# Edge sums with the selection matrix as TensorE's weights, then a copy and two transposes

## The diff under test

The sums of a group are `S^T rows`: the selection matrix stands as weights and 256 columns of rows move past it, one matmul a tile instead of two. The result lies with pairs on the partitions, so ScalarE copies it to SBUF (`act_sums`, into four buffers `Y` in memory that was unused there), TensorE turns it by two transposes into the other half of the same bank (`pe_turn`), and VectorE's add takes it from there. For the hot tiles the high and the low part of x lie side by side, so one matmul of 512 columns takes the place of two of 256; ScalarE copies the high sum, and VectorE adds the low one to it.

```diff
-HOT_COPY = {tile - 4: j for j, tile in enumerate(HOT_TILES)}
+HOT_COPY = {tile - 5: j for j, tile in enumerate(HOT_TILES)}
...
+        Y = [v[:, 256 * i:256 * i + 256].bitcast(F32) for v in (di, ei) for i in range(2)]
...
@@ dve_add
-            e.wait_ge(s_sum, l * T + min(T, TA * w + TA))
-            e.tensor_tensor(o, o, bank[2 + wg % 3][:, 0:256].rearrange("p (q c) -> p q c", c=16), ALU.add).then_inc(s_za, 1)
+            e.wait_ge(s_turn, wg + 1)
+            e.tensor_tensor(o, o, bank[2 + wg % 3][:, D:2 * D].rearrange("p (q c) -> p q c", c=16), ALU.add).then_inc(s_za, 1)
...
@@ pe_hot
-                for part in range(2):
-                    side = xh[0:PB, j, :] if part == 0 else x_part(x_low, j, j + 1)[:, 0, :]
-                    mm = e.matmul(bank[5][:, 0:D], hot[0:PB, j, :], side, start=(j + part == 0), stop=(j == JB - 1 and part == 1))
+                k = [h for h, (first, end) in enumerate(X_HOMES) if first <= j < end][0]
+                sides = x_split[k][0:PB, j - X_HOMES[k][0], :, :].rearrange("p b f -> p (b f)")
+                mm = e.matmul(bank[5][:, :], hot[0:PB, j, :], sides, start=(j == 0), stop=(j == JB - 1))
...
+        def dve_hot_add(e, q):
+            e.wait_ge(s_hcopy, q + 1)
+            e.tensor_tensor(GH[:, q % 2, :], bank[5][:, D:2 * D], GH[:, q % 2, :], ALU.add).then_inc(s_hrow, 1)
...
@@ act_layer, at each tile t
+                if t >= TA and t % TA == 0 and t <= T:
+                    act_sums(e, l, t // TA - 1)
...
@@ pe_sums_of
-            for c in range(2):
-                if ahead:
-                    e.matmul(bank[2 + wg % 3][:, c * 128:(c + 1) * 128], h1w[:, (NW - 1) % 2, c * 128:(c + 1) * 128], Cs[:, w % 2, :],
-                             start=True, stop=False)
-                for i in range(TA):
...
-                    mm = e.matmul(bank[2 + wg % 3][:, c * 128:(c + 1) * 128], rows,
-                                  S[0:k, n % NSS, :], start=(i == 0 and not ahead), stop=(i == TA - 1))
-                    if c == 1:
-                        mm.then_inc(s_sum, 1)
+            if ahead:
+                e.matmul(bank[2 + wg % 3][:, 0:D], Cs[:, w % 2, :], h1w[:, (NW - 1) % 2, :], start=True, stop=False)
+            for i in range(TA):
...
+                e.matmul(bank[2 + wg % 3][:, 0:D], S[0:k, n % NSS, :], rows, start=(i == 0 and not ahead),
+                         stop=(i == TA - 1)).then_inc(s_sum, 1)
+
+        def act_sums(e, l, w):
+
+            wg = l * NA + w
+            e.wait_ge(s_sum, l * T + min(T, TA * w + TA))
+            if wg > 3:
+                e.wait_ge(s_turn, wg - 3)
+            e.copy(Y[wg % 4], bank[2 + wg % 3][:, 0:D]).then_inc(s_whole, 1)
+
+        def pe_turn(e, l, w):
+
+            wg = l * NA + w
+            e.wait_ge(s_whole, wg + 1)
             for c in range(2):
...
+                mm = e.transpose(bank[2 + wg % 3][:, D + c * 128:D + (c + 1) * 128], Y[wg % 4][:, c * 128:(c + 1) * 128], idn[:, :])
+            mm.then_inc(s_turn, 1)
...
@@ pe_layer, at each tile t
                 if t < T:
                     pe_sums_of(e, l, t)
+                if t >= 4 and t % TA == 1 and t - 2 < T:
+                    pe_turn(e, l, (t - 4) // TA)
```

More of the change, by code:

```diff
@@ L171 @@
 HOT_SUM = {tile - 9 + i: (j, i) for j, tile in enumerate(HOT_TILES) for i in range(4)}
-HOT_COPY = {tile - 4: j for j, tile in enumerate(HOT_TILES)}
-X_PARTS = ((0, 6), (6, 12), (12, 17), (17, 20))
-X_HOMES = ((0, 12), (12, 17), (17, 20))
+HOT_COPY = {tile - 5: j for j, tile in enumerate(HOT_TILES)}
+X_PARTS = ((0, 8), (8, 16), (16, 18), (18, 20))
+X_HOMES = ((0, 16), (16, 18), (18, 20))
 X_LOAD = {185 + 6 * i: i for i in range(4)}
@@ L272, in program @@
         bas = [bas0, bas1]
-        x_raw = [lay(RX, ((JB, D), F32), ((12, D), F32))[1], lay(RX, ((48, D), F32), ((5, D), F32))[1],
-                 RY[:, 18240:18240 + 3 * D].rearrange("p (j f) -> p j f", f=D)]
+        x_room = [lay(RX, ((16, 2, D), F32))[0], lay(RX, ((24, 2, D), F32), ((2, 2, D), F32))[1],
+                  RY[:, 18240:18240 + 4 * D].rearrange("p (j b f) -> p j b f", b=2, f=D)]
+        x_raw = [v[:, :, 1, :] for v in x_room]
         _, _, hot_at, hot_src, hot_ramp, GH = lay(
@@ L293, in program @@
         with ExitStack() as inner:
-            xh = inner.enter_context(nc.sbuf_tensor("xh", [128, JB, D], F32R))
-            xl0 = inner.enter_context(nc.sbuf_tensor("xl0", [128, 12, D], F32R))
+            xs0 = inner.enter_context(nc.sbuf_tensor("xs0", [128, 16, 2, D], F32R))
             inner.enter_context(nc.sbuf_tensor("kept_W1", [128, 4096], F32))
[L297 to L300, removed]
+            xs1 = inner.enter_context(nc.sbuf_tensor("xs1", [128, 2, 2, D], F32R))
+            inner.enter_context(nc.sbuf_tensor("kept_RY", [128, 18736], F32))
+            xs2 = inner.enter_context(nc.sbuf_tensor("xs2", [128, 2, 2, D], F32R))
+        x_split = [xs0, xs1, xs2]
+        x_high, x_low = [v[:, :, 0, :] for v in x_split], [v[:, :, 1, :] for v in x_split]
         Dg = [D8[:, 0, :], D8[:, 1, :], D8c]
@@ L358, in program @@
                                     "y", "bn", "sq", "gather", "xd", "md"))
+        s_hcopy, s_whole, s_turn = k_cp, k_row, k_st
         s_xin, s_xhi, s_xlo, s_hat, s_hsrc, s_hone, s_hsum, s_hrow = [k_own, k_y, k_bn, k_sq], k_ix, k_rows, [k_prod, k_mm], k_z, k_x, k_tr, k_ht
@@ L684, in act_high @@
             e.wait_ge(s_xin[i], 16)
-            e.copy(xh[0:PB, a:b, :], x_part(x_raw, a, b)).then_inc(s_xhi, 1)
+            e.copy(x_part(x_high, a, b), x_part(x_raw, a, b)).then_inc(s_xhi, 1)
         def dve_low_x(e, i):
@@ L689, in dve_low_x @@
             e.wait_ge(s_xhi, i + 1)
-            e.tensor_tensor(x_part(x_low, a, b), x_part(x_raw, a, b), xh[0:PB, a:b, :].bitcast(F32), ALU.subtract).then_inc(s_xlo, 1)
+            e.tensor_tensor(x_part(x_low, a, b), x_part(x_raw, a, b), x_part(x_high, a, b).bitcast(F32), ALU.subtract).then_inc(s_xlo, 1)
         def sp_hot(e, q):
@@ L730, in act_hot @@
             e.wait_ge(s_hsum, q + 1)
-            e.copy(GH[:, q % 2, :], bank[5][:, 0:D]).then_inc(s_hrow, 1)
+            e.copy(GH[:, q % 2, :], bank[5][:, 0:D]).then_inc(s_hcopy, 1)
+        def dve_hot_add(e, q):
+            e.wait_ge(s_hcopy, q + 1)
+            e.tensor_tensor(GH[:, q % 2, :], bank[5][:, D:2 * D], GH[:, q % 2, :], ALU.add).then_inc(s_hrow, 1)
         def dve_fix_indices(e):
@@ L750, in dve_layer @@
                     dve_low_x(e, X_LOW[t])
+                if l == 0 and t + 3 in HOT_TILES:
+                    dve_hot_add(e, HOT_TILES.index(t + 3))
                 if l == 0 and t in HOT_MAKE:
@@ new lines, in pe_sums_of @@
+            if ahead:
+                e.matmul(bank[2 + wg % 3][:, 0:D], Cs[:, w % 2, :], h1w[:, (NW - 1) % 2, :], start=True, stop=False)
+            for i in range(TA):
+                n, k = l * T + t - TA + 1 + i, edge_rows(t - TA + 1 + i)
+                if n in PLACE:
+                    rows = G[0:k, PLACE[n] % NG, :]
+                    e.wait_ge(s_land[PLACE[n] % NG], 16 * (PLACE[n] // NG + 1))
+                else:
+                    q = HOT_TILES.index(n)
+                    rows = GH[0:k, q % 2, :]
+                    e.wait_ge(s_hrow, q + 1)
+                e.matmul(bank[2 + wg % 3][:, 0:D], S[0:k, n % NSS, :], rows, start=(i == 0 and not ahead),
+                         stop=(i == TA - 1)).then_inc(s_sum, 1)
```

## What the kernel has to compute

```python
for l in range(2):
    W = jnp.einsum('rb,bio->rio', coeff[l], basis[l])      # 8 relations, 256 x 256
    all_h = jnp.einsum('ni,rio->rno', h, W)
    msg = all_h[etype, src] * norm
    agg = jax.ops.segment_sum(msg, dst, num_segments=2500)
    h = agg + bias[l]                                       # relu after the first
x = layernorm(x + h)
...
x = layernorm(x + mean_layers(x))                           # three layers and two products
```

## Baseline

| what | value |
| --- | --- |
| profiled execution, its own time | 2258.97 us |
| its span in the profile | 2257.2 us |
| granted TensorE clock, mean | 0.897 of full speed |
| TensorE (PE) busy | 1804.9 us, 80% |
| TensorE weight loads (PEld) busy | 1530.2 us, 68%, beside PE |
| VectorE (DVE) busy | 1218.2 us, 54% |
| ScalarE (ACT) busy | 494.7 us, 22% |
| GpSimd (POOL) busy | 1277.3 us, 57% |
| chain that ended last | PE 66%, DVE 11%, issue 10%, another core or an unknown queue 9%, ACT 2% |

### Profiler output for the unedited kernel

The page is one execution under the profiler, slowest core; times in us unless marked ns, Lnnn a source line. Parts: engine busy times, 40 slices in busy tenths (PEclk is TensorE's granted clock), DMA queues, the critical chain, the costliest instruction groups (busy, mean ns, idle before and its releaser), DMA issues.

```text
span 2257.2 us, 33002 instructions
## 1 busy us (share of the span) xinstructions
PE 1804.9 (80%) x10363; PEld 1530.2 (68%) x10363; DVE 1218.2 (54%) x4065; ACT 494.7 (22%) x1040; POOL 1277.3 (57%) x1307
## 2 busy tenths in 40 slices
PE   5576777888888888776788778878977787999997
PEld 3565656776777777665677667666766676777775
DVE  7767756666666665545566664443444445322344
ACT  2001112111111112112122223344211111343322
POOL 6666667666667666556666666665666666100011
PEclk9789888999999989787889898998898988999999
DMA  7333353333333333333333334444333334130011
GB/s 233 94 96 99 104 145 98 97 102 97 93 99 103 96 96 100 90 99 101 112 101 112 110 108 135 127 127 130 102 101 106 103 102 111 35 99 9 1 37 47
DMA packets 148685, 223.18 MB, mean 99 GB/s; under 512 B 79261, under 2 KB 104508, under 8 KB 148508
## 3 DMA queue, kind: packets, MB, share of 16 engines
q0 software_dynamic: 61152, 166.68, 26.1%
q1 hardware_dynamic: 51260, 40.65, 6.1%
q10 hardware_dynamic: 36096, 13.70, 2.3%
HBM read 203.66 MB, written 17.27 MB: 98 GB/s over the span
## 4 chain that ended last, share of the span: by engine, by line
PE 66%; DVE 11%; issue 10%; another core or an unknown queue 9%; ACT 2%; DVEq 1%; ACTq 1%; DMA 0%; POOL 0%; POOLq 0%
PE bank L1155 23%; PE bank L997 13%; PE bank L1418 8%; PE bank L723 4%; PE bank L980 3%; PE bank L1047 3%; DVE RY L667 3%; PE bank L1384 2%; PE bank L1428 1%; DVE RY L659 1%; DVE hot L709 1%; PE bank L979 1%; PE bank L1026 1%; DVE RY L544 1%
## 5 line engine op out<-in xcount | busy, mean ns | idle before, releaser
L1155 PE MATMUL bank<-RY 128*128 128x128 f32 x5088 | 759.2, 298 | 114.1 <-issue 96.9
L1155 PEld LDWEIGHTS bank<-RY 128*128 128x128 f32 x5088 | 715.4, 213 | 163.1 <-issue 121.3
L388 POOL DMA_INDIRECT RY<-in_x,si x627 | 641.4, 1023 | 309.7 <-issue 161.0
L388 POOL DMA_INDIRECT RY<-H,si x630 | 598.4, 950 | 344.8 <-issue 147.1
L667 DVE TENSOR_SCALAR RY<-iot,c,wgt 128x128 f32<-128x128 f32 x1290 | 440.9, 351 | 548.2 <-PE bank L1155 295.9
L997 PE MATMUL bank<-RX,RY 128*128 128x256 f32 x704 | 199.2, 410 | 70.1 <-DVE RY L659 47.1
L826 ACT CAST RY<-bank 128x320 uint8<-128x320 f32 x215 | 91.2, 424 | 689.0 <-PE bank L980 365.5
L659 DVE TENSOR_TENSOR RY<-RY,bank 128x256 f32 x430 | 178.4, 415 | 66.7 <-PE bank L1155 25.5
L1418 PE MATMUL bank<-Ar,hs 125*128 125x500 f32 x800 | 203.9, 405 | 0.0
L545 DVE TENSOR_SCALAR RY<-iotN,bcol 128x320 bf16<-128x320 f16 x645 | 202.8, 314 | 0.0
L980 PE MATMUL bank<-RY 128*128 128x320 bf16 x645 | 186.6, 323 | 15.7 <-DVE RY L545 9.2
(11 more groups left out here) (160 smaller groups left out, 1737.2 us busy)
## 6 DMA issues: line engine op xcount, KB each, us to landing
RY<-H,si POOLq DMA_INDIRECT x630
RY<-in_x,si POOLq DMA_INDIRECT x627
Ad<-RY ACTq DMA_DIRECT2D x215, 40.0 KB
A<-Ad SPq DMA_DIRECT2D x22, 312.5 KB
D<-Ad SPq DMA_DIRECT2D x14, 305.2 KB
RX<-in_basis ACTq DMA_DIRECT2D x2, 2048.0 KB
AhG<-Ad SPq DMA_DIRECT2D x6, 610.4 KB
H<-RY SPq DMA_DIRECT2D x23, 128.0 KB
```

What stands on the lines that cost most here:

```text
L388: e.indirect_dma_start(G[0:k, slot, :], None, table, bass.IndirectOffsetOnAxis(ap=index[0:k, t:t + 1], axis=0)).then_inc(s_land[slot], 16)
L1155: mm = e.matmul(bank[2 + wg % 3][:, c * 128:(c + 1) * 128], rows, S[0:k, n % NSS, :], start=(i == 0 and not ahead), stop=(i == TA - 1))
```

## A guess before measuring

TensorE was taken to bound the kernel, GpSimd's indirect loads second. Of about 170 us more TensorE work (200 us transposes, less 20 and 7), 45 us lands on the path: 2263 + 45 = 2308 us, between 2235 and 2375.

## On the chip

Change in run time: +1.4%.

The changed kernel takes 2294.9 us (median of eight runs, 2287.2 to 2307.0) where the kernel before takes 2263.9 us: the ratio is 1.0141, with a 95% interval of 1.0119 to 1.0163. That is 31 us more.

The account below looks back on a forecast made before the run.

Parts of the forecast that it names:

- TensorE sets the pace.: Where the change acts, TensorE is the limit: busy 80% of the span, 66% of the chain that ended last.
- The wide form saves 0.05 us a group, 20 us, and the hot tiles 7 us.: Edge sums: six 256-column instructions take 1.29 us against 1.34, 430 groups; hot tiles: about 1.1 us against 1.19, 72 batches.
- A transpose takes 0.23 us, a pair 0.46 us, 200 us in all.: Two new transposes after each group's sums, estimated at 0.11 + 0.12 us each, add 200 us of TensorE time.
- TensorE's work grows by about 170 us.: Net TensorE work: 200 us of transposes, less 20 us on the sums and 7 us on hot tiles.
- ScalarE has room, but TensorE must now meet it two tiles after each group.: ScalarE's copies, 160 us on an engine 22% busy, fit, but it works in order, behind the counts' stores; no price.
- A quarter to a third of 170 us lands on the path.: Only 45 us of TensorE's added work lengthens the kernel, since in many groups TensorE waits for rows.
- The other side: Rows limit most groups; transposes fill idle time, earlier slots and shorter group ends give about 30 us: 2233 us; faster 0.25.

Follow-up runs that it names:

- hot part alone: Kernel before with only the hot tiles' change (one 512-column matmul for two of 256, ScalarE's copy, VectorE's add of the low sum): 2283.3 us, 0.9985 of before.
- the wide form alone: Changed kernel without ScalarE's copy of the sums and without the transposes, VectorE adding the unturned sum: 2255.9 us, 0.986 of before.
- the turn without wait: Changed kernel with ScalarE copying a constant and the transposes turning a constant matrix, TensorE not waiting for the copy: 2289.2 us, 1.000 of before.
- its second run: Changed kernel as it is, timed again on the chip of the later runs: 2317.7 us, 1.0179 of before.
- the wait without turn: Changed kernel with copy and TensorE's wait kept, a one-column matmul replacing the two transposes, VectorE adding the unturned sum: 2313.6 us, 1.010 of before.
- the later turn: Changed kernel with transposes and VectorE's add of nearly every group one tile later, all work kept: 2298.0 us, 1.0074 of before.

## Afterwards

### Why the prediction came out near, and which steps of it failed

The change makes the kernel 31 us slower (2263.9 to 2294.9 us); I had forecast 45 us slower. **The main cause is a new wait: TensorE reaches the transposes before ScalarE has copied the sums.** TensorE sat idle 374.7 us ahead of them in the profile. Keeping that wait but reducing the transposes to one column left the kernel at 1.010 of the time before, whereas without copy, wait and transposes it was at 0.986. Putting the transposes and VectorE's add one tile later, with all work kept, brought the changed kernel from 1.018 to 1.007. The transposes' side (their TensorE time, the copies, VectorE waiting for the transposes) comes second: doing it without the wait brought 0.986 to 1.000, and so spent just what the wide form gains.

Step by step:

- **"TensorE sets the pace."** It held: 66% of the chain before, 60% after. What I did not see is that a part of the chain would move to ScalarE: it and its DMA issues hold 9% after, 3% before.
- **"The wide form saves 0.05 us a group, 20 us, and the hot tiles 7 us."** It held: 1.29 us for six instructions was met in the chain, and the form with the hot part, without turn and copy, gained 31 us (interval 25 to 39 us) against 27 us expected. The hot part alone gave 3.5 us, with an interval from 0 to 7 us; five of its instructions took 1.15 us, not 1.1 us.
- **"A transpose takes 0.23 us, a pair 0.46 us, 200 us in all."** This is the term that was mis-sized. The pair adds 0.22 us in a running queue, which makes 95 us for 430 of them. I had set a mean of 434 ns for a transpose against 312 ns for a matmul instruction beside it and called the difference work. It was not: the same 44 old transposes have a median of 421 ns before and 273 ns after, with nothing about them changed but the waits: 40 of them came out of a wait before, 4 after. A duration out of a wait, or at the low clock, is not a price. The page's busy time of the new ones, 190.7 us, looks like my 200 us, but it counts each pair's whole duration, a part of which overlaps the instructions around it: where the transposes waited for nothing it was still 175.8 us. A pair that comes out of a wait shows 0.44 us in the chain. The Trainium skill ("TensorE: Matmul & The Clock Gate", Part 4: PE-mode transpose) tells of about 275 ns for a 128x128 bf16 transpose within a kernel, most of it the latency of the access to SBUF. This trace agrees in length, 273 ns in float32, and shows in the chain that 0.11 us of it is what one more transpose adds.
- **"TensorE's work grows by about 170 us."** It failed with the term above. At the full clock it grows by 430 x (1.29 + 0.22 - 1.34) = 73 us, less 3 us for the hot tiles. TensorE's busy time grew by 26.1 us only. The clock, granted more often (0.932 against 0.897), is not the main reason: with the same transposes and no wait it was 0.902, and busy time was 1837.8 us against 1804.9 us before, 32.9 us more. The wide form with the hot part takes 44.5 us off the busy time (1760.4 us at 0.897), the transposes put 77 us on without the wait and 71 us with it.
- **"ScalarE has room, but TensorE must now meet it two tiles after each group."** The mechanism was named and given no price. It is the main cause. 22% busy said nothing of it: a copy takes only 0.37 us, but it came late. For about half of TensorE's 374 us of waiting ScalarE was at work (the sums' copy itself, the counts' copy and store, clearing); for the other half it stood idle itself.
- **"A quarter to a third of 170 us lands on the path."** The share was a guess, and it was laid on too large a sum. The work without the wait costs 32 us more than the form alone; the wait another 1.4% to 1.8%. So 45 us came near 31 us through a too dear transpose and an unpriced wait that offset each other: that the figure came out near is luck.
- **The other side ("rows limit most groups, the transposes fill idle time, 2233 us").** It was half seen: what the form gives was there, but the transposes' side did not vanish in idle time.

What stays open: why the total of TensorE's idle time hardly grew (452.3 to 457.8 us) although 374.7 us of it now lies at the turn. Much of the waiting that stood before the sums, the products and the transposes of the node rows has moved there; the runs show that taking the new wait away gives time back, not which of the old waits it covers. Open too is why ScalarE's copy often starts late with ScalarE free: in 65 of the 232 waits of over 0.1 us ahead of the transposes, with 162 us of TensorE's waiting between them, the copy began over 0.3 us after the record of the sums' last matmul had ended and ScalarE was free. In the kernel before, VectorE's add of the sums started over 0.3 us after both the sums' record and VectorE's last work in 57 of 430 groups; there TensorE did not have to wait for it at once. That the changed kernel has less room for such delays would fit, but no run shows it.

### What to carry to other kernels

A step that sends a result from TensorE through another engine and back is priced by whether that engine is done when TensorE comes for it, not by that engine's busy share (22% here). Put the return one unit of work later before counting its instructions: here this alone gave back about 60% of the loss. Take an instruction's price from the chain where the queue runs on, not from a mean that holds waits or the low clock.

### What the runs showed of the hardware that I had not expected

**The clock was granted more often with the wait than without.** The profiles without it (before, the wide form alone, the turn without wait, the hot part alone) show 0.897, 0.897, 0.902 and 0.893; those with it (after, its second run, the wait without turn, the later turn) 0.932, 0.936, 0.921 and 0.921. Over all runs the two sets touch: the transposes without a wait reach 0.913, the later turn goes down to 0.907. What it is worth per group is seen in the chain: six instructions of the sums take 1.29 us at 2.4 GHz and 2.56 us at 1.2 GHz (granted clock 0.53 from 570 to 573 us), and the slow ones at 570.55 us follow a stretch in which TensorE had been idle for 4.04 us. The Trainium skill ("TensorE: Matmul & The Clock Gate", Part 1: The HAM clock gate) says that the throttled state is the default and activity releases it, which agrees with that row. That the new waits cost less clock because they are spread over more and shorter pieces is an argument, not shown by a run.

**The same kernel before took 2263.9 us beside one set of runs and 2286.8 and 2284.3 us beside the others**, 1% apart, nearly as much as the effect. The two latter are from two chips, so a time has to be set against the kernel before as timed beside it.
